# VectorE's order at the end of a pair-step: value scaling first, then a rotary operation that waits for the next scores

## What was changed

`scale_y` loses its wait for the next scores. The rotary operation moves from between or after the row maxima to the end of the pair-step, behind `scale_y`, and takes that wait over: cosines in odd pair-steps, the sine addition of the same group in the next even one. In a step that has neither, the next row maximum carries the wait. The cosines of group 1 of the first batch move ahead of the loop.

```diff
-                def cosines(b, g, copied):
+                def cosines(b, g, copied, next_scores=None):
                     wait(dve, s_pcopy, copied)
+                    scores_ready(next_scores)
...
-                def add_sines(b, g):
+                def add_sines(b, g, next_scores=None):
                     wait(dve, s_qcos, b * QG + (g + 1))
                     wait(dve, s_qsin, b * QG + (g + 1))
+                    scores_ready(next_scores)
...
-                def scale_y(b, p, next_scores=None):
-
-                    wait(dve, s_pv, b * PAIR + (p + 1))
-                    wait(dve, s_rb, b * PAIR + (p + 1))
+                def scores_ready(next_scores):
+
                     if next_scores is not None:
                         wait(dve, s_qk, next_scores + 1)
                         wait(dve, s_exp, next_scores * 2 - 1)
+
+                def scale_y(b, p):
+
+                    wait(dve, s_pv, b * PAIR + (p + 1))
+                    wait(dve, s_rb, b * PAIR + (p + 1))
...
-                    if first and p < 3:
-                        dve.wait_ge(s_qk, p + 1)
-                        wait(dve, s_exp, 2 * p - 1)
+                    if first and p == 0:
+                        dve.wait_ge(s_qk, 1)
...
-                    if p % 2 == 1 and not (last and p > 5):
-                        nb, g = divmod(p // 2 + 1, QG)
-                        add_sines(b + nb, g)
                     row_max(b, 2 * p + 1)
-                    if p == 0:
-                        cosines(b, 1, use(-1 if first else b - 1, "q1") + 1)
-                    elif p % 2 == 0 and not (last and p > 4):
-                        nb, g = divmod(p // 2 + 1, QG)
-                        cosines(b + nb, g, use(b, f"q{g}", last) + 1)
...
-                        scale_y(b, p - 2, None if last and p == PAIR - 1 else P_next)
+                        scale_y(b, p - 2)
+                    P_next = None if last and p == PAIR - 1 else P_next
+                    if p in Q_STEP and not (last and p > 3):
+                        nb, g = Q_STEP[p]
+                        cosines(b + nb, g, use(b, f"q{g}", last) + 1, P_next)
+                    elif p % 2 == 0 and not (last and p > 4):
+                        nb, g = divmod(p // 2 + 1, QG)
+                        add_sines(b + nb, g, P_next)
+                    else:
+                        scores_ready(P_next)
...
                 add_sines(0, 0)
+                cosines(0, 1, use(-1, "q1") + 1)
```

## What the kernel has to compute

```python
x = x + 0.5 * ffn(layernorm(x)); x = x + attn(layernorm(x)); x = x + 0.5 * ffn(layernorm(x))

def attn(x):                                   # x: (8, 256, 128)
    q, k, v = heads(x @ Wq), heads(x @ Wk), heads(x @ Wv)
    q, k = rope(q), rope(k)                    # x1*cos - x2*sin, x1*sin + x2*cos
    att = softmax(causal(q @ k.T / 8))         # 256 x 256 for each head
    return merge(att @ v) @ Wo
```

## The kernel as it stood

| | |
|---|---|
| time, median of 3 runs | 540.14 us (537.82 to 540.53) |
| profiled execution, its time | 538.48 us |
| profiled execution, its span | 536.7 us |
| TensorE busy | 447.2 us (83%) |
| VectorE busy | 338.1 us (63%) |
| ScalarE busy | 306.4 us (57%) |
| GpSimd busy | 199.8 us (37%) |
| chain that ended last | PE 65%, DVE 16%, issue 6%, ACT 5%, POOL 4% |

### Profiler output for the unedited kernel

One profiled execution on the slowest core, in us unless ns is written; L12 is line 12 of the kernel. 1 busy time (PEld: TensorE's weight loads), 2 busy tenths in 40 slices (PEclk: granted clock), 3 DMA queues, 4 the chain that ended last, 5 costly groups with the idle time before them and its releaser, 6 DMA issues.

```text
span 536.7 us, 11191 instructions
## 1 busy us (share of the span) xinstructions
PE 447.2 (83%) x3234; PEld 312.3 (58%) x3248; DVE 338.1 (63%) x1430; ACT 306.4 (57%) x995; POOL 199.8 (37%) x250
## 2 busy tenths in 40 slices
PE   0945799985589999999999999999999665579995
PEld 0834667651356666666676766666666435467763
DVE  4798476635666565566565656656566389666662
ACT  1417443321278778787787877877888440833331
POOL 2004775003154373544644536346233000677200
PEclk9975699996589999999999999999999895579999
DMA  8933322000011011111111010110110021122102
GB/s 264 412 117 70 80 73 56 1 1 1 20 41 40 22 40 26 35 34 29 35 25 40 20 41 20 39 40 20 40 29 14 1 79 40 52 77 73 38 1 79
DMA packets 24066, 29.04 MB, mean 54 GB/s; under 512 B 7888, under 2 KB 18256, under 8 KB 23760
## 3 DMA queue, kind: packets, MB, share of 16 engines
q1 hardware_dynamic: 20800, 21.41, 14.0%
q0 software_dynamic: 3072, 6.30, 4.3%
q10 hardware_dynamic: 144, 0.76, 0.4%
HBM read 15.87 MB, written 4.19 MB: 37 GB/s over the span
## 4 chain that ended last, share of the span: by engine, by line
PE 65%; DVE 16%; issue 6%; ACT 5%; POOL 4%; DMA 2%; DVEq 1%; ACTq 0%; SPq 0%; POOLq 0%
PE bank L571 11%; PE bank L684 9%; PE bank L662 7%; PE bank L653 5%; PE bank L635 5%; PE bank L650 5%; PE bank L696 5%; POOL bufB L347 4%; PE bank L620 4%; PE bank L671 4%; DVE bufB L1228 3%; PE bank L558 3%; PE bank L534 2%; DVE xn L958 2%; PE bank L547 1%
## 5 line engine op out<-in xcount | busy, mean ns | idle before, releaser
L347 POOL DMA_INDIRECT bufB<-gather_table,token_u x64 | 65.6, 1026 | 97.1 <-DVE token_u L1048 78.5
L863 ACT COPY bufB<-bank 128x384 f32<-128x384 f32 x128 | 61.2, 478 | 46.5 <-PE bank L662 37.8
L1228 DVE TENSOR_TENSOR bufB<-bank,bufB 128x256 f32<-128x256 f32 x64 | 27.2, 425 | 92.3 <-PE bank L653 82.5
L381 POOL TENSOR_TENSOR inv_wide<-rinv,const 128x256 f32<-128x256 f32 x64 | 49.2, 769 | 80.8 <-DVE rinv L1219 80.8
L662 PE MATMUL bank<-const,bufC 128*128 128x128 f32 x384 | 68.7, 288 | 0.0
L571 PE MATMUL bank<-bufA,bufB 128*128 128x256 bf16 (+1 forms) x370 | 62.0, 324 | 4.8 <-issue 4.2
L372 POOL TENSOR_TENSOR bufA<-bufA,const 128x512 f32<-128x512 f32 x32 | 43.4, 1356 | 56.9 <-DMA bufA<-bufA 56.9
L856 ACT ACTIVATE bufC<-bufB,nmax 128x256 f32<-128x256 f32 x128 | 63.9, 499 | 0.0
L662 PEld LDWEIGHTS bank<-const,bufC 128*128 128x128 f32 x384 | 41.8, 141 | 34.8 <-issue 28.2
L854 ACT ACTIVATE bufC<-bufB,nmax 128x128 f32<-128x128 f32 x128 | 52.2, 408 | 11.8 <-DVE nmax L1238 11.2
L571 PEld LDWEIGHTS bank<-bufA,bufB 128*128 128x128 bf16 x384 | 37.4, 98 | 28.9 <-issue 4.3
(11 more groups left out here) (139 smaller groups left out, 911.1 us busy)
## 6 DMA issues: line engine op xcount, KB each, us to landing
bufA<-bufA SPq DMA_DIRECT2D x128, 64.0 KB, 2.0
w_gu<-gate_up_dram SPq DMA_DIRECT2D x1, 4096.0 KB, 12.7
w_down<-down_dram SPq DMA_DIRECT2D x1, 2048.0 KB, 17.1
gather_table<-xn SPq DMA_DIRECT2D x2, 1024.0 KB, 10.9
x<-x_dram SPq DMA_DIRECT2D x4, 256.0 KB, 6.5
gather_table<-wdense SPq DMA_DIRECT2D x2, 512.0 KB, 3.8
bufB<-gather_table,token_u POOLq DMA_INDIRECT x64, 2.7
const<-shape_constants_dram ACTq DMA_DIRECT2D x1, 741.5 KB, 5.2
```

The source lines that it names most:

```text
L347: nc.gpsimd.indirect_dma_start(out=rows[:, j, :], out_offset=None, in_=table, in_offset=bass.IndirectOffsetOnAxis(ap=token_u[:, j:j + 1], ...
L863: nc.scalar.copy(pT[:, h % 4, :], bank[4 + h % 2][:, 0:3 * P]).then_inc(s_pt, 1)
```

## Expected

The prediction took TensorE to set the attention stage's time, so VectorE changes count only where TensorE waits. It summed -8.6 (scaling wait) + 2.6 (second pair-steps) + 1.5 (slower additions) = -4.5 us, to 535.6 us, range 531.5 to 540.5.

## Measured

Run time went up by 2.2%.

The changed kernel takes 551.50 us (median of 4 runs, 547.61 to 553.26) against 539.92 us for the kernel before (4 runs): a ratio of 1.0216, 95% interval 1.0173 to 1.0260. It is 11.6 us slower. The profiled execution's span is 549.7 us, 13.0 us longer than before, and all of that lies in the attention: the last scores matmul of the run starts at 426.3 us instead of 412.9 us, the first at 147.0 instead of 147.1.

What follows compares the result with a forecast made beforehand.

Steps and rivals of the forecast that it cites:

- TensorE loses about 8.6 us because the scaling waits for the next scores, and the change gives nearly all of it back: TensorE's wait for the value product's scaling: 32 uncovered steps of 0.27 us, 8.6 us, nearly all of which should go.
- The rotary operation delays the first row maximum by its extra length, about 0.3 us, which the order of TensorE's work mostly covers: Between scores and first row maximum: sine addition 0.57 us or cosines 0.69 us replace a 0.34 us scaling; mostly covered.
- In the second pair-step of a batch 0.33 us are lost, 2.6 us in all: Second pair-step of each batch, where TensorE already stands 0.32 us for the query copy: 8 x 0.33 = 2.6 us lost.
- An addition costs its own duration at the new place, at most 1.5 us more in all: VectorE's sine additions: one per batch runs beside GpSimd's key rotation and may take longer, put at 1.5 us.
- the sum: The forecast's total change to the kernel's time: -8.6 + 2.6 + 1.5 = -4.5 us, giving 535.6 us.
- The strongest way to the other side: ScalarE's copies delayed 0.3 us in all 64 pair-steps: 19 us against 8.6, 551 us; slower by over 0.5%: 0.16.

## Afterwards

### Why the prediction was wrong

The main cause of the measured outcome: the sine additions were moved to a point in VectorE's order where their operand is not yet there. The changed kernel waits 28.2 us on VectorE for GpSimd's sine products, where the kernel before waited 1.2 us. With the additions alone put back to their old place, the kernel took 532.43 us instead of 551.50; with the sines made without the DMA ahead of them, and VectorE's order as changed, 527.87 us.

Point by point:

- *TensorE loses about 8.6 us because the scaling waits for the next scores, and the change gives nearly all of it back.* Right in kind, a little small. With only that wait moved off the scaling, the kernel took 529.70 us against 539.12, 9.4 us less, and TensorE's wait for the scaling fell from 9.6 to 0.7 us. In the changed kernel the gain is used up again by the additions.
- *The rotary operation delays the first row maximum by its extra length, about 0.3 us, which the order of TensorE's work mostly covers.* For the length this holds: with the sines early and the order as changed, ScalarE's wait for the maxima rises from 11.2 to 28.3 us and the kernel is still 11.3 us faster than before.
- *In the second pair-step of a batch 0.33 us are lost, 2.6 us in all.* The place was right, the size was not: TensorE's wait there for the query copy was 1.35 us in the step looked at, where it had been 0.32 us, and 10.4 us over the run where it had been 3.5 us. Part of that is the additions' wait; with the sines made without the DMA it was 7.6 us, 4.1 us more than before. The rows named for this step would give less than the 0.33 us: an addition of 0.57 us in place of a scaling of 0.34 us is 0.23 us.
- *An addition costs its own duration at the new place, at most 1.5 us more in all.* This is the step that failed. The additions did not get longer, 756 ns on average against 784, and the wait ahead of them, which stands at nothing in the sum, came to 28.2 us. I priced the moved instruction by how long it runs and did not ask when its operand is ready there. The trace of before held the answer: a query copy at 273.05 us, its sines from 277.55 to 278.82, the next scores done at 279.17, and the addition at 280.40. At the old place the sines had 1.6 us to spare; at the new one, right behind those scores, 0.35 us. Then the change itself spent that margin: the later maximum delays the exponential, which delays the query copy, which delays the next sines. From a query copy to the next scores it was 6.12 us in the kernel before (273.05 to 279.17) and 5.10 in the changed one (283.55 to 288.65), while the sines were done 5.77 us after the copy in both.
- *The strongest way to the other side: later first exponentials delay ScalarE in every step, 551 us.* The time came out there, and the exponentials were late, but not by the operation's length, as I had it. They were late because VectorE stood at the addition. That the time is close to this figure is chance.

Why a wait of under 1 us does not stay on VectorE: the engine carries out its instructions in order, and row maxima whose scores had been there since 288.65 us started at 290.12, behind the addition. The Trainium skill says this of the queue, in "PSUM — Partial Sum Buffer", section "Engine vs sequencer instructions": the queues of ScalarE, VectorE and GpSimd are strictly first in, first out; the trace agrees, with those 1.47 us.

Because the next query copy hangs on these maxima, the path from one query copy to the next (copy, swap, sines, addition, maximum, exponential) took 8.13 us for two pair-steps, where the kernel with only the scaling freed had its query copies 7.64 us apart. That uses up the gain, but by itself it loses nothing against the kernel before, whose copies stand 8.27 us apart in these steps. The loss comes on top because the loop has no slack. Of thirty distances between query copies eight are 1.0 to 2.0 us longer than before, 11.9 us together; in five of the eight the swap came late, the sines 5.6 to 5.9 us after their copy instead of 4.5, and the next query copy was late by about as much. With only the scaling freed, sines that came 6.09 us after their copy left the next copy at 7.44 us. In two more TensorE's granted clock was 0.50 (1.2 GHz) for 3.4 us where it had been 1.00 (2.4 GHz) before, once with TensorE standing at the query copy as it fell, and two matmuls of the key and value projection took 2.07 us there instead of 1.13.

TensorE waited for this path at other places: over the run 10.4 us for the query copy, 8.0 us for a late scaling and 4.7 us for a late inverse, together 23.1 us, where the kernel before had 3.5 + 9.6 + 0 = 13.1 us in the same three rows.

The carried wait for the scores, which the change is named for, is not the cause: with it taken off the rotary operations, and carried by a one-column multiplication behind them, the kernel was not faster, at 556.95 us, and still waited 21.6 us for the sines. What the cosines' new place costs stays open: with the additions alone put back the kernel was still 2.7 us slower than with only the scaling freed (529.70 us).

### What to carry to other kernels

When an instruction is moved earlier in an engine's order, look up when its last operand lands, not how long it runs: in an in-order engine an instruction that comes early and waits delays everything behind it, even work whose operands are ready. A margin read from the trace of before shrinks by what the change itself gains or delays, and if the path from the moved instruction leads back to its own operand, the wait does not stay a one-time cost: the loop has no slack left, and each later delay in it goes through whole. An early, useful part (here the freed scaling, 9.4 us) can be taken by itself.

### What the runs showed of the hardware that was not expected

- From a query copy's start to the start of the sines lie about 4.5 us, with four DMA issues of 0.59 us (median) each on one queue and 2.0 us (median) from issue to landing. In the changed kernel a few of these paths took 5.6 us or more. After the copy at 247.69 us the last of the four pieces landed 3.2 us after its issue, the sines started at 253.34, and the addition behind them waited 2.00 us. The kernels with the scaling alone or the additions put back have such late swaps as well, with landings of up to 3.9 and 3.7 us; in the kernel before the longest is 2.7 us. No run isolated what makes a piece late.
- In the kernel with the scaling alone, VectorE stood 2.98 us and 2.91 us at "issue" ahead of a row maximum, 67 us apart, which is two batches, one turn of the loop. The two other kernels in which an added one-column multiplication carries the wait have two such waits each, 4.7 us in all with the additions put back and 4.9 us with the wait taken off the rotary operations; the three kernels without it have none. So the times of these three kernels hold something that the multiplication may bring with it. The cause was not tested.
- The same addition took 0.66 us at 280.40 us and 1.16 us at 298.56 us in the kernel before, the latter beside GpSimd's addition for the keys. The Trainium skill, "SBUF — State Buffer", section "Who interferes with whom", states that a VectorE instruction with two SBUF inputs contends with a GpSimd instruction that reads SBUF; the trace agrees, with 1.16 against 0.66 us, in a case where both read two SBUF operands. At 280.40 us it is GpSimd that loses: its widening of the inverse, which starts 0.16 us behind the addition, takes 0.97 us, and 0.61 at 276.53 us.
